# Staging keys and queries on ScalarE by block copies, and opening the new values with a transpose, in a delta-rule and mixture-of-experts block

**Trace summary.** One profiled execution on the slowest core, in us unless ns is written; L12 is line 12 of the kernel. 1 busy time (PEld: TensorE's weight loads), 2 busy tenths in 40 slices (PEclk: granted clock), 3 DMA queues, 4 the chain that ended last, 5 costly groups with the idle time before them and its releaser, 6 DMA issues.

```text
span 1470.2 us, 44281 instructions
## 1 busy us (share of the span) xinstructions
PE 1311.3 (89%) x16560; PEld 993.9 (68%) x16560; DVE 1149.2 (78%) x2202; ACT 768.1 (52%) x1829; POOL 860.9 (59%) x1332
## 2 busy tenths in 40 slices
PE   2537699999999999999999999999999999999987
PEld 1123568677776868677686867777686777768776
DVE  4475879798897979798797979888797988977542
ACT  3223355656465555656465565645555565645354
POOL 0417366574756757474676657475674747567233
PEclk9998699999999999999999999999999999999999
DMA  3000000000000000000000000000000000000000
GB/s 155 0 8 2 1 2 2 16 2 17 2 17 2 17 2 2 16 3 19 2 16 2 2 16 2 17 2 19 2 16 2 2 17 2 10 2 9 2 8 8
DMA packets 5409, 16.28 MB, mean 11 GB/s; under 512 B 576, under 2 KB 576, under 8 KB 4800
## 3 DMA queue, kind: packets, MB, share of 16 engines
q1 hardware_dynamic: 5184, 13.28, 2.5%
HBM read 9.09 MB, written 4.19 MB: 9 GB/s over the span
## 4 chain that ended last, share of the span: by engine, by line
PE 39%; DVE 31%; issue 19%; ACT 6%; POOL 3%; DVEq 1%; ACTq 0%; POOLq 0%
DVE X L890 9%; DVE tmp L888 8%; PE ps_prep L432 6%; PE ps_f L393 6%; PE ps_f L395 4%; PE ps_f L394 4%; DVE cv L853 3%; PE ps_b L491 2%; PE ps_f L563 2%; PE ps_prep L427 2%; PE ps_f L564 2%; DVE xn L820 2%; DVE x2n L820 2%; DVE hid L997 2%; PE ps_w L476 1%
## 5 line engine op out<-in xcount | busy, mean ns | idle before, releaser
L997 DVE TENSOR_TENSOR hid<-silu,ps_f 128x512 f32<-128x512 f32 x240 | 164.2, 685 | 123.8 <-PE ps_f L395 96.8
L1105 POOL TENSOR_TENSOR UF<-Uh 128x128 f32<-128x128 f32 x64 | 36.8, 575 | 379.0 <-ACT Uh L682 379.0
L393 PE MATMUL ps_f<-x2T_high,w_low 128*128 128x512 f32 (+1 forms) x496 | 239.4, 483 | 16.6 <-DVE hid L997 13.4
L735 ACT ACTIVATE silu<-ps_f 128x512 f32<-128x512 f32 x240 | 141.3, 594 | 201.0 <-PE ps_f L395 141.8
L729 ACT ACTIVATE wsum<-ps_f,mixw 128x128 f32<-128x128 f32 x576 | 163.1, 369 | 126.7 <-PE ps_f L564 126.6
L890 DVE TENSOR_TENSOR X<-X,tmp 128x960 f32<-128x960 f32 (+14 forms) x240 | 203.1, 846 | 9.3 <-issue 4.7
L888 DVE TENSOR_TENSOR tmp<-G,X 128x960 f32<-128x960 f32 (+14 forms) x240 | 191.3, 797 | 21.3 <-POOL G L1086 13.2
L563 PE MATMUL ps_f<-w_all,hid 128*128 128x128 f32 x1024 | 200.3, 277 | 1.5 <-DVE hid L997 0.9
L564 PE MATMUL ps_f<-w_all,hid 128*128 128x128 f32 x1024 | 198.8, 276 | 0.0
L394 PE MATMUL ps_f<-x2T_low,w_high 128*128 128x512 f32 (+1 forms) x496 | 197.1, 397 | 0.0
L395 PE MATMUL ps_f<-x2T_high,w_high 128*128 128x512 f32 (+1 forms) x496 | 196.7, 397 | 0.0
(11 more groups left out here) (130 smaller groups left out, 2572.3 us busy)
## 6 DMA issues: line engine op xcount, KB each, us to landing
xin<-in_x SPq DMA_DIRECT2D x16, 256.0 KB, 2.7
out_y<-x SPq DMA_DIRECT2D x16, 256.0 KB, 2.1
hid<-in_split SPq DMA_DIRECT2D x1, 1925.0 KB, 12.6
w_all<-in_weights SPq DMA_DIRECT2D x1, 1352.5 KB, 8.4
c_all<-in_consts SPq DMA_DIRECT2D x1, 1243.0 KB, 5.4
hid<-in_split SPq DMA_DIRECT2D x1, 256.0 KB, 5.6
```

Source lines behind the costliest of these rows:

```text
L393: pe.matmul(o, lhs[1], rhs[0], start=True, stop=False)
L997: dve.tensor_tensor(hid[:, k, :], silu[:, k % 2, :], bank[:, :], ALU.mult).then_inc(ffn_dve, 1)
```

**Old kernel.**

| what | value |
|---|---|
| time, median of 3 (lowest to highest) | 1473.19 us (1472.39 to 1473.56) |
| profiled execution: time, span | 1472.02 us, 1470.2 us |
| TensorE, VectorE busy | 1311.3 us (89%), 1149.2 us (78%) |
| GpSimd, ScalarE busy | 860.9 us (59%), 768.1 us (52%) |
| GpSimd's masks KX (L1096), QX (L1097) | 167.3 us, 153.2 us, 256 each |
| chain that ended last | PE 39%, DVE 31%, issue 19%, ACT 6%, POOL 3% |

**Reference program.**

```python
x = x + attn(layernorm(x)); x = x + ffn(layernorm(x))

# attn: k, q, v = short_conv(x @ W.T + b); k, q to unit length per head; b = eta * k; v = eta * silu(v)
def step(carry, xs):                       # one chunk of tokens, for each sequence and head
    W_t, W_avg = carry
    T = tril(Bi @ Ki.T, k=-1)
    Ui = inv(eye + T) @ (Vi - Bi @ W_t)    # "new values"
    W_new = W_t + Ki.T @ Ui
    W_avg_new = coef1 * W_avg + coef2 * W_t + Ki.T @ (Ui * w_i)
    O_i = Qi @ W_avg * a + Qi @ W_t * c + T_mat * (Qi @ Ki.T) @ Ui
# then o is normalized per head, times rms_w, times Wout

# ffn: per expert silu(gate(x)) * up(x), down; weighted sum of 2 experts; plus sigmoid-gated shared expert
```

**Modification.** Keys: ScalarE copies 32 rows of K at a time, 4 heads, to their block of KX; the rest of KX is zeroed once. Queries: ScalarE writes QX by a copy of all 128 rows, scaled for each row by a 0 or 1 of the mask. So the grouping of heads is another: KX parts them by blocks of 32 rows, QX by their place in such a block; the mask of UX and the columns of the outputs follow. GpSimd keeps only QZ, and TensorE waits for that at the outputs and no longer at the scores. New values open with a transpose in place of the matmul with the negated identity, and the sign goes into wout_s. VectorE's update of Wm waits for the outputs before it only in the second half of a chunk. KX is zeroed by one more memset at the start. All places in the order are new ones, with 4 more a step for the blocks.

```diff
 PLACES = dict(
-        solve=(105, 110, 117, 119, 121, 122, 123, 125, 129, 133, 134, 140, 141, 144, 145, 148, 149, 152, 153, 154,
-        159, 160, 161, 162, 164, 167, 169, 173, 174, 175),
+        solve=(108, 114, 116, 126, 127, 129, 130, 131, 136, 138, 142, 144, 147, 149, 150, 151, 156, 158, 161, 163,
+        164, 165, 172, 173, 176, 180, 181, 182, 183, 187),
-        stage=(137, 196, 207, 285),
+        stage=(154, 210, 217, 299),
+        blocks=(143, 170, 252, 294),
...
 # TensorE
-                pe.wait_ge(q_staged, done(n.at(NJ, j)))
+                pe.wait_ge(blocks_sb, done(n.at(NJ, j)))
...
-                mm = pe.matmul(ps_a[:, 0:P], X[:, v, 0, j, :], minus_ident, start=True, stop=fresh,
-                               skip_group_check=True)
+                mm = pe.transpose(ps_a[:, 0:P], X[:, v, 0, j, :], ident)
...
             def outputs(n, s, v, j):
+                pe.wait_ge(q_staged, done(n.at(NJ, j)))
...
                 for g in range(4):
+                    heads = lambda ap: ap.rearrange("p (a g c) -> p g a c", a=4, g=4)[:, g]
                     for b, r in enumerate(rows):
-                        mm = pe.matmul(ps_b[r, 32 * g:32 * g + 32], ST[:, b, g, :], UX[:, b, 32 * g:32 * g + 32],
+                        mm = pe.matmul(heads(ps_b[r, 0:P]), ST[:, b, g, :], heads(UX[:, b, :]),
...
 # ScalarE
+            def blocks(n, u, j):
+
+                act.wait_ge(units, done(n.at(2, 1)))
+                act.wait_ge(s_ps, done(n.at(NJ, j - 2)))
+                Kj, Qj = (t[:, u, j, :].rearrange("p (b t) -> p b t", b=GB) for t in (K, Q))
+                for h in range(4):
+                    r = slice(32 * h, 32 * h + 32)
+                    act.copy(KX[r, j % 2, :, h, :], Kj[r])
+                    ins = act.activation(QX[:, j % 2, :, h, :], Qj, ACT.Copy, scale=headmask[:, CT * h:CT * h + 1])
+                ins.then_inc(blocks_sb, 1)
...
 # VectorE
+            dve.memset(KX[:, :, :, :, :], 0.0)
...
-                    dve.tensor_scalar(wout_s[:, :], wout, rmsw, None, ALU.mult).then_inc(ready, 1)
+                    dve.tensor_scalar(wout_s[:, :], wout, rmsw, -1.0, ALU.mult, ALU.mult).then_inc(ready, 1)
...
                 dve.wait_ge(q_staged, done(n.at(NJ, -NJ - 1)))
+                dve.wait_ge(blocks_sb, done(n.at(NJ, -NJ - 1)))
...
-                dve.wait_ge(o_ps, done(n.at(NJ, j - 1)))
+                if h == 1:
+                    dve.wait_ge(o_ps, done(n.at(NJ, j - 1)))
...
-                dve.tensor_tensor(UX[:, :, :], ps_b[:, :].rearrange("p (b d) -> p b d", b=GB), over(diagmask, 1, GB),
+                dve.tensor_tensor(UX[:, :, :], ps_b[:, :].rearrange("p (b d) -> p b d", b=GB), over(groupmask, 1, GB),
...
 # GpSimd
-                for b in range(GB):
-                    pool.tensor_tensor(KX[:, s, b], over(Kj[:, b], 1, 4), headmask.rearrange("p (h t) -> p h t", t=CT), ALU.mult)
-                    pool.tensor_tensor(QX[:, s, b], over(Qj[:, b], 1, 4), groupmask.rearrange("p (h t) -> p h t", t=CT), ALU.mult)
                 pool.tensor_tensor(QZ[:, s], Qj, over(neg_inv_tri[:, NJ * rs + j, :], 1, GB), ALU.mult).then_inc(q_staged, 1)
```

More of the change, by code:

```diff
@@ L95 @@
 PLACES = dict(
-        solve=(105, 110, 117, 119, 121, 122, 123, 125, 129, 133, 134, 140, 141, 144, 145, 148, 149, 152, 153, 154,
-        159, 160, 161, 162, 164, 167, 169, 173, 174, 175),
[L98 to L101, removed]
-        ln1=(4,),
-        xn1=(9,),
@@ L104 @@
[L104 to L116, removed]
-        stage=(137, 196, 207, 285),
-        conv=(32, 39, 41, 47),
@@ L119 @@
[L119 to L127, removed]
+        ffn=(370, 375, 380, 382, 387, 389, 392, 396, 400, 404, 407, 408, 412, 414, 418, 421, 422, 426, 427, 429, 430,
+        432, 433, 441, 448, 457, 459, 462, 474, 477, 479, 481, 482, 488, 494, 499, 502, 508, 510, 513, 519, 526, 528,
@@ new lines @@
+        531, 532),
+        solve=(108, 114, 116, 126, 127, 129, 130, 131, 136, 138, 142, 144, 147, 149, 150, 151, 156, 158, 161, 163,
+        164, 165, 172, 173, 176, 180, 181, 182, 183, 187),
+        xout=(345,),
+        ln1=(4,),
+        keys=(178, 207, 238, 281),
+        xn1=(8,),
+        carry=(14,),
+        prep=(17, 24, 27, 30, 48, 60, 73, 77, 93, 98, 103, 107, 113, 118, 121, 124),
+        ln2=(362,),
+        S=(192, 223, 267, 312),
+        xn2=(364,),
+        u0=(194, 213, 253, 290),
@@ new lines @@
+        w0=(196, 222, 260, 305),
+        Z=(227, 249, 276, 368),
+        u1=(200, 232, 263, 316),
+        w1=(202, 242, 273, 338),
+        usum=(203, 208, 257, 304),
+        conv=(34, 41, 43, 49),
+        rep=(206, 239, 283, 319),
+        stage=(154, 210, 217, 299),
+        O=(215, 246, 293, 324),
+        mix=(53,),
+        cross=(55, 57, 59, 64, 69, 74, 83, 94, 97, 100, 101, 104, 109, 111, 125),
+        inverse=(63,),
+        blocks=(143, 170, 252, 294),
+        route=(437,),
+        osquare=(326,),
@@ L128 @@
+        osum=(330,),
+        onorm=(333,),
+        oT=(340,),
 )
@@ L304, in delta_rule_moe_block @@
             count(n, "act") for n in ("prep_act", "squares", "v_silu", "inverse_spread", "kt_sb", "u_sb", "o_sb", "o_squared", "o_root", "oT_sb"))
-        ffn_act, exp_done, std_ready, std2_ready, xT_high, x2T_high = (
-            count(n, "act") for n in ("ffn_act", "exp_done", "std_ready", "std2_ready", "xT_high", "x2T_high"))
+        ffn_act, exp_done, std_ready, std2_ready, xT_high, x2T_high, blocks_sb = (
+            count(n, "act") for n in ("ffn_act", "exp_done", "std_ready", "std2_ready", "xT_high", "x2T_high", "blocks_sb"))
         xb_ready, gram_done, q_staged, u_summed, y_ready = (
@@ L753, in body @@
                         widen(m)
+                    elif kind == "blocks":
+                        blocks(m, u, j)
                     elif kind == "keys":
@@ L1093, in stage @@
                 pool.wait_ge(units, done(n.at(2, 1)))
-                Kj, Qj = (t[:, u, j, :].rearrange("p (b t) -> p b t", b=GB) for t in (K, Q))
-                for b in range(GB):
-                    pool.tensor_tensor(KX[:, s, b], over(Kj[:, b], 1, 4), headmask.rearrange("p (h t) -> p h t", t=CT), ALU.mult)
-                    pool.tensor_tensor(QX[:, s, b], over(Qj[:, b], 1, 4), groupmask.rearrange("p (h t) -> p h t", t=CT), ALU.mult)
+                Qj = Q[:, u, j, :].rearrange("p (b t) -> p b t", b=GB)
                 pool.tensor_tensor(QZ[:, s], Qj, over(neg_inv_tri[:, NJ * rs + j, :], 1, GB), ALU.mult).then_inc(q_staged, 1)
```

**After the run.** The kernel now needs 3.0% less time.

The changed kernel takes 1430.07 us (1429.47 to 1431.51, 4 runs) against 1473.38 us of the kernel before in the same rounds: ratio 0.9701, 95% interval 0.9684 to 0.9718. It is 43.3 us faster; I had forecast 20.2 us.

The account below looks back on a forecast made before the run. The prediction took TensorE's nearly full queue as the bound, with VectorE close behind. From 1473 us it took 18 for transposes and 8 for masks and added 6 for ScalarE's blocks: 1453 us, range 1430 to 1482.

Parts of the forecast that it names:

- the new order: The changed places of work in all engines' fixed order; counted as nothing in the forecast.
- transposes: On TensorE, 128 openings of new values go from two passes to one, 55.4 to 37.6 us: 17.8 us saved.
- masks gone: GpSimd loses 320 us of masking inside the solve; at least 16 us over 16 steps, counted as 8.
- ScalarE's blocks: ScalarE gains 159 us of copies; 64 blocks of 2.5 us delay emptying FFN banks, charged 0.1 us each, 6 us.
- the rival: Every ScalarE block holds up an FFN bank by 0.8 us, 51 us: about 1500 us; slower had chance 0.22.
- nearly full: TensorE's queue mid-run, busy 262.0 of 276 us: time is won where its work or its waits shrink.
- GpSimd's interference with VectorE: In the solve, 384- and 256-element updates take 1393 and 1255 ns against 818 for 512; at least 1.0 us a step goes.

**Why the prediction had the direction and not half of the gain.**

**The main cause is the new order of the work, with the masks off GpSimd.** With keys and queries staged on no engine, so that the order could be compared by itself, the old order took 1458.99 us and the new one 1411.33 us: 48.5 us by the ratios. With ScalarE's copies in place the same two orders took 1496.7 and 1430.07 us, 66 us apart. The prediction counted the new order as nothing. That is the step that failed. It had looked at the change as a list of instructions taken away and added; all engines here issue in one fixed order, and where a piece stands in it decides who waits.

**That the direction came right was luck.** What the forecast added up, transposes, masks gone and ScalarE's blocks (its copies of one chunk), made the kernel 22 us slower when the old order stayed (1496.7 us). That is close to the 1500 us of the rival that the forecast held to be less likely, that each block holds up one of the FFN's PSUM banks; in that run TensorE's waits for ScalarE's silu, which empties them, went from 1.1 to 19.8 us between 300 and 1200 us. The term put at nothing turned this loss into a gain.

**Neither half of the change gains without the other.** ScalarE's staging alone, in the old order, made the kernel 29 us slower than before (1504.86 us). The new order with GpSimd's masks made it 38 us slower at the better of two places tried (1511.63 us), since GpSimd's queue then delays the products that VectorE's solve needs: VectorE was idle for 64.9 us until one of them came, against 13.2 us before.

**The account, by runs.** All numbers are differences of ratios times 1474 us, taken one step after the other. In the old order the transposes, with the later wait of the Wm update, give 7 us (1504.86 to 1496.7 us). Taking GpSimd's masks away with nothing in their place gives 9 us; this one is worked out, by adding those 7 us to the kernel before, and was not run. The new order then gives 48 us, and ScalarE's blocks take 20 back. 7 + 9 + 48 - 20 = 44, the measured gain by the ratio 0.9701. The terms must add up to it, as each step starts where the last one ended, so the sum is no check on them; on another path they come out otherwise, since the blocks cost 38 us in the old order.

**The transposes: 18 us forecast, 7 us measured**, give or take 4, with the matmul openings put back alone (1438.94 us). The saving of busy time came as forecast, 17.6 us (37.8 after 55.4), but a microsecond of TensorE's busy time was not a microsecond of the run.

**TensorE was not nearly full.** The forecast read 262.0 of 276 us busy as a full queue. Durations of matmuls overlap, and waits hide in them. TensorE's timeline of the kernel before (start, duration):

```profile
702.69 1.13 PE L427 MATMUL ps_prep<-sq,c_all 128*128 128x512 f32 x2
703.25 0.79 PE L393 MATMUL ps_f<-x2T_high,w_low 128*128 128x512 f32 x1
703.88 0.40 PE L394 MATMUL ps_f<-x2T_low,w_high 128*128 128x512 f32 x1
...
705.89 0.40 PE L395 MATMUL ps_f<-x2T_high,w_high 128*128 128x512 f32 x1
706.12 0.40 PE L393 MATMUL ps_f<-x2T_high,w_low 128*128 128x512 f32 x1
706.36 0.40 PE L394 MATMUL ps_f<-x2T_low,w_high 128*128 128x512 f32 x1
```

Matmuls of 0.40 us start 0.23 us apart when nothing holds them, and the one at 703.25 shows 0.79 us of busy time and keeps the next one 0.63 us away. An estimate from the starts between 300 and 1200 us: take for each kind of matmul the spacing to the next start that one case in twenty undercuts, and add these up. Of a step of 84.2 us before, that is 57 us if each line of the program is a kind, and 72 us if the line that follows counts too. So TensorE had between a seventh and a third of each step to lose, and the order took from it: without any staging, the time beyond these spacings fell from 26.3 us a step in the old order to 21.8 in the new, or from 12.0 to 9.9 by the second way; just ahead of the openings alone it fell from 2.7 to 0.8 us, or from 1.3 to 0.2. The Trainium skill (Perfetto Trace Analysis, Identifying the Most-Contended Engine) says that TensorE's matmul busy share is no good measure of how close a kernel is to the roofline, since matmuls are pipelined, and the busy share of weight loads is better. The trace agrees: 89% and 90% matmul busy, 68% weight loads, before and after.

**GpSimd's interference with VectorE: right in kind, read from the wrong rows.** The forecast took two long updates of the solve, 1393 ns for 384 elements and 1255 for 256, as slowed by GpSimd's masks, and so at least 16 us of VectorE's time as theirs. With staging moved alone they fell to 559 and 543 ns and VectorE's busy time by 23 us. But the trace of the kernel before has them beside GpSimd's sums of the experts' outputs, in 14 of 16 steps, and not beside the masks; without the masks the sums met other operations, so that a product of 192 elements rose from 345 to 767 ns. In the changed kernel the two updates still take 782 and 749 ns, beside the same sums. What went where the staging had stood, in the operations of 448 elements and more, is 21 us. About 9 us showed in the time by the account above, where 8 was forecast: the size came right, from rows that show something else. The Trainium skill (SBUF — State Buffer, SBUF: two separate sides) says that VectorE with two SBUF inputs and a GpSimd operation that reads SBUF take an exclusive lock on a shared pair of ports, and that the loser waits for the whole instruction. The lengths agree: the update of 384 elements at 573.62 us took 1.51 us and ended 0.42 us after the sum that had started before it, and a GpSimd mask lasted 0.45 us undisturbed and 1.38 us beside the solve in the kernel before.

**ScalarE's blocks: 6 us forecast, 20 us measured**, 38 in the old order. The copies were dearer than their like that reads PSUM (293 and 401 ns against 255 and 365, 177.7 us against 159), and as ScalarE works in order, a block of 2.8 us delays whatever stands behind it. In the old order VectorE's wait for ScalarE's pre at the convolution went from 21.1 to 43.3 us; in the new order it is 7.4 us even with the blocks. That wait alone does not set the price: with the blocks at other places of the old order it was back at 21.0 us, and the kernel took 1513.42 us, as the scores then waited for the blocks. Which delays make up the 20 us in the new order no run shows.

**What stays open** is which of the new places give the 48 us. The waits that went are those of the openings for VectorE's solve and state update, 18.3 us between 300 and 1200 us in the pair without staging, or 1.7 of the 3.0 us that a step became shorter; no run moved those places alone. Giving the blocks alone the neighbours of the new order, in the old one, did not help (1513.42 us).

**What to carry to other kernels.**

Where all engines follow one fixed order, expect to place work anew that moves to another engine; its worth can't be read from the engines' busy times: the same staging lost 29 us in the old order and belongs to a gain of 43 in the new. Before calling TensorE full, look at the spacings between its starts, not at its busy share. Before blaming an engine for a slow operation, read from the timeline what ran beside it. To price an order, take the disputed work out altogether and time both orders without it.

**What the runs showed of the hardware.**

A ScalarE copy scaled for each row by an operand, SBUF to SBUF, took 401 ns for 128x128, and a plain copy of 32x128 293 ns: with a quarter of the rows, and without the scale, it still took three quarters of the time.

VectorE's update of 384 elements took 559 ns with nothing of GpSimd beside it and 1.51 us when a GpSimd sum of 1.38 us had started 0.29 us before it.

In the run with TensorE's longest waits its granted clock fell. In the new order with GpSimd's masks at the blocks' places, the middle stretches show a mean of 0.95 to 0.96 in the clock's column (last but two), with TensorE busy 91% of the time, after waits of up to 5.6 us; before and after the change it is 1.00 in the middle:

```profile
368.00:644.00 276.00, 251.09 (x3242) 188.24 (x3234) 224.93 (x426) 148.15 (x356) 151.76 (x249) 0.96 0.03 8
644.00:920.00 276.00, 250.93 (x3141) 189.03 (x3133) 218.43 (x417) 148.10 (x355) 153.19 (x253) 0.95 0.03 8
```

Of the two levels, 1.2 and 2.4 GHz, some of that stretch was at the lower one, and that is part of that run's loss.
